# Entry into the routed experts: register reads a batch earlier, rows of tile 0 turned inside the shared experts, its up products ahead of the last down product

### What does this kernel compute?

```python
# x: (16, 256, 512); TOP_K = 2 of E = 8 experts, I = 352, shared experts 704 wide
x = x + tanh(g_xattn) * xattn(layernorm(x), ctx, ctx)      # stages one and two of the kernel
h = layernorm(x)                                           # 4096 rows of 512
probs = softmax(h @ gate_w.T)
routing_weights, selected = top_k(probs, 2)                # then divided by their sum
out = (silu(h @ shared_gate.T) * (h @ shared_up.T)) @ shared_down.T
g = einsum('nh,eih->nei', h, expert_gate)
u = einsum('nh,eih->nei', h, expert_up)
y = einsum('nei,ehi->neh', silu(g) * u, expert_down)
out = out + einsum('neh,ne->nh', y, combine)               # combine: the two weights of a row, else 0
x = x + tanh(g_ffn) * out
```

### What does the change do?

TensorE's four register reads of tiles 0 and 1 move from behind the last shared down product to step NS - 6 of the shared loop. Tile 0 is turned in step NS - 2, and ScalarE and VectorE split it between that shared step and the last one. Tile 1 is turned ahead of the down product of step NS - 2, as before. The up products of tile 0 and the turning of tile 2 go ahead of the last shared down product, and the splits of tile 2 and h of tile 0 move forward on their engines. The helper functions move up in the text unchanged and are cut here. The arithmetic stays the same.

```diff
@@ ScalarE @@
             for n in range(NS):
                 silu_shared(n)
                 high_shared(n)
+                if n == NS - 2:
+                    for k in range(2):
+                        act.wait_ge(split_store[k], 8 * (NM - KEPT))
+                    xe_high_of(0, 0)
...
-            for k in range(2):
-                act.wait_ge(split_store[k], 8 * (NM - KEPT))
-            act.wait_ge(experts_ready, 1)
-            xe_high_of(0, 0)
             xe_high_of(1, 1)
             silu_routed(0, 0)
+            xe_high_of(2, 0)
             for j in range(NJ):
                 k = j % 2
                 if j + 1 < NJ:
                     silu_routed(j + 1, 1 - k)
-                if j + 2 < NJ:
+                if j >= 1 and j + 2 < NJ:
                     xe_high_of(j + 2, k)
@@ VectorE @@
                 if b >= 1 and r in (3, 4):
                     acc_of(b - 1, r - 3)
...
-            xe_low_of(0, 0)
+                if n == NS - 2:
+                    xe_low_of(0, 0)
+
             xe_low_of(1, 1)
+            h_routed(0, 0)
+            xe_low_of(2, 0)
             for q in range(2):
                 acc_of(B - 1, q)
-            h_routed(0, 0)
             for j in range(NJ):
                 k = j % 2
                 if j + 1 < NJ:
                     h_routed(j + 1, 1 - k)
-                if j + 2 < NJ:
+                if j >= 1 and j + 2 < NJ:
                     xe_low_of(j + 2, k)
@@ TensorE @@
-            for n in range(NS + 2):
-                if n < NS:
-                    up_shared(n)
-                if n == 4:
-                    rank_in_tile()
-                if n == NS:
-                    pe.wait_ge(experts_ready, 1)
-                if n >= NS:
-                    turn_x(n - NS, n % 2)
-                if n >= 2:
-                    down_shared(n - 2)
...
-            pe.wait_ge(h_pad, 1)
-            pe.wait_ge(chunk_low, NM)
-            for j in range(2):
-                look_up_buffer(j)
-                look_up_needed(j)
-            up_routed(0, 0)
+            for n in range(NS + 2):
+                if n < NS:
+                    up_shared(n)
+                if n == 4:
+                    rank_in_tile()
+                if n == NS - RS:
+                    pe.wait_ge(experts_ready, 1)
+                    for j in range(2):
+                        look_up_buffer(j)
+                        look_up_needed(j)
+                if n == NS - 2:
+                    turn_x(0, 0)
+                if n == NS:
+                    turn_x(1, 1)
+                if n == NS + 1:
+                    pe.wait_ge(h_pad, 1)
+                    pe.wait_ge(chunk_low, NM)
+                    up_routed(0, 0)
+                    turn_x(2, 0)
+                if n >= 2:
+                    down_shared(n - 2)
+
             for j in range(NJ):
                 k = j % 2
                 if j + 1 < NJ:
                     up_routed(j + 1, 1 - k)
                 if j + 2 < NJ:
                     look_up_buffer(j + 2)
-                    turn_x(j + 2, k)
+                    if j:
+                        turn_x(j + 2, k)
                 turn_h(j, k)
```

More of the change, by code:

```diff
@@ L1178, in _ @@
                 act.wait_ge(s, 16 * B)
[L1179 to L1189, removed]
             def silu_routed(j, k):
@@ L1213, in y_of @@
                                scale=slots[:, j, 1:2].bitcast(F32)).then_inc(y_ready, 1)
-            for k in range(2):
-                act.wait_ge(split_store[k], 8 * (NM - KEPT))
-            act.wait_ge(experts_ready, 1)
-            xe_high_of(0, 0)
+            for n in range(NS):
+                silu_shared(n)
+                high_shared(n)
+                if n == NS - 2:
+                    for k in range(2):
+                        act.wait_ge(split_store[k], 8 * (NM - KEPT))
+                    xe_high_of(0, 0)
+                for m in range(KEPT, NM):
+                    if store_step(m) == n:
+                        store_split(m)
+                if n == 2:
+                    exponentials()
+                for m in range(NM):
+                    if chunk_step(m) == n:
+                        chunk_high_of(m)
             xe_high_of(1, 1)
             silu_routed(0, 0)
+            xe_high_of(2, 0)
             for j in range(NJ):
@@ L1374, in chunk_low_of @@
                 dve.tensor_tensor(low, raw, high.bitcast(F32), ALU.subtract).then_inc(chunk_low, 1)
[L1376 to L1387, removed]
             def h_routed(j, k):
@@ L1403, in xe_low_of @@
                                          in1=x_ps[:, :], op0=ALU.mult, op1=ALU.add).then_inc(xe_low, 1)
-            xe_low_of(0, 0)
+            first_expert()
+            for n in range(NS):
+                b, r, _ = of_step(n)
+                h_shared(n)
+                if n in routing:
+                    routing[n]()
+                low_shared(n)
+                for m in range(NM):
+                    if chunk_step(m) == n:
+                        chunk_low_of(m)
+                if b >= 1 and r in (3, 4):
+                    acc_of(b - 1, r - 3)
+                if n == NS - 2:
+                    xe_low_of(0, 0)
             xe_low_of(1, 1)
+            h_routed(0, 0)
+            xe_low_of(2, 0)
             for q in range(2):
                 acc_of(B - 1, q)
-            h_routed(0, 0)
             for j in range(NJ):
@@ L1523, in turn_x @@
                 mm.then_inc(xe_made, 1)
-            for s in keep["shared_loaded"]:
-                pe.wait_ge(s, 16)
-            for n in range(NS + 2):
-                if n < NS:
-                    up_shared(n)
-                if n == 4:
-                    rank_in_tile()
-                if n == NS:
-                    pe.wait_ge(experts_ready, 1)
-                if n >= NS:
-                    turn_x(n - NS, n % 2)
-                if n >= 2:
-                    down_shared(n - 2)
             def turn_h(j, k):
@@ L1587, in down_routed @@
                 mm.then_inc(down_made, 1)
-            pe.wait_ge(h_pad, 1)
-            pe.wait_ge(chunk_low, NM)
-            for j in range(2):
-                look_up_buffer(j)
-                look_up_needed(j)
-            up_routed(0, 0)
+            for s in keep["shared_loaded"]:
+                pe.wait_ge(s, 16)
+            for n in range(NS + 2):
[19 more added lines that the diff above has]
+                    down_shared(n - 2)
             for j in range(NJ):
```

### Where does the old version spend its time?

How to read it: one execution, slowest core, us unless ns; L and a number is a source line. 1 busy time by engine, 2 the same in 40 slices (tenths; PEclk the granted TensorE clock), 3 DMA queues, 4 the chain that set the end, 5 groups by cost and what they waited for, 6 DMA issues and landing times.

```text
span 1092.6 us, 21090 instructions
## 1 busy us (share of the span) xinstructions
PE 1038.0 (95%) x6586; PEld 938.6 (86%) x6586; DVE 574.5 (53%) x1092; ACT 479.9 (44%) x922; POOL 576.1 (53%) x533
## 2 busy tenths in 40 slices
PE   6999999799999998899999999989999999999995
PEld 5899988799889996788999999978888888888884
DVE  6666775367777776476555555433333333333331
ACT  3343445454565554344444444334444444444442
POOL 7889882477766766107775000124554455545442
PEclk9999999899999999799999999999999999999998
DMA  9998883468667759836588999668798998865554
GB/s 352 379 328 297 297 310 104 142 221 313 237 242 252 266 218 374 316 105 193 183 273 287 332 324 328 211 185 238 192 222 223 227 207 192 191 112 99 103 100 58
DMA packets 102676, 252.21 MB, mean 231 GB/s; under 512 B 13089, under 2 KB 21921, under 8 KB 101825
## 3 DMA queue, kind: packets, MB, share of 16 engines
q1 hardware_dynamic: 65760, 160.97, 43.4%
q0 software_dynamic: 24864, 64.46, 25.1%
q10 hardware_dynamic: 11968, 25.69, 6.5%
HBM read 146.34 MB, written 104.73 MB: 230 GB/s over the span
## 4 chain that ended last, share of the span: by engine, by line
PE 52%; DVE 3%; issue 1%; ACT 1%; DMA 0%; POOL 0%; POOLq 0%; DVEq 0%; ACTq 0%
PE mm_ps L1569 17%; PE mm_ps L1494 13%; PE mm_ps L1584 10%; PE mm_ps L1506 6%; PE x_ps L1522 3%; PE h_ps L1543 2%; DVE h L1347 0%; DMA out_dram<-pair,slots 0%; ACT L1149 0%; DVE acc L1368 0%; ACT a_split L1158 0%; DVE xt L1402 0%; DVE a_split L1357 0%; DVE experts_f L1326 0%; DVE ring L1374 0%
## 5 line engine op out<-in xcount | busy, mean ns | idle before, releaser
L1569 PE MATMUL mm_ps<-ring,xt 128*128 x1136 | 196.2, 325 | 3.6 <-issue 2.3
L1569 PEld LDWEIGHTS mm_ps<-ring,xt 128*128 128x128 f32 x1136 | 187.1, 190 | 11.1 <-issue 4.8
L1494 PEld LDWEIGHTS mm_ps<-xt,ring 128*128 128x128 f32 x1408 | 183.8, 193 | 10.6 <-issue 1.9
L1494 PE MATMUL mm_ps<-xt,ring 128*128 128x256 f32 x1408 | 186.3, 285 | 1.5 <-PEq L552 0.9
L1392 DVE SCALAR_TENSOR_TENSOR h<-silu,mm_ps 128x352 f32<-128x352 f32 x71 | 37.0, 521 | 235.1 <-ACT silu L1194 235.1
L929 PE MATMUL y_ps<-ring 128*128 128x512 f32 x384 | 120.3, 426 | 2.1 <-DVE ring L819 1.3
L1584 PE MATMUL mm_ps<-ring,ht_split 128*128 (+1 forms) x426 | 117.7, 411 | 2.8 <-issue 0.5
L1471 POOL DMA_INDIRECT out_dram<-pair,slots x36 | 57.3, 1591 | 85.0 <-ACT pair L1212 52.2
L1506 PE MATMUL mm_ps<-ring,a_split 128*128 128x512 f32 x352 | 98.2, 397 | 3.5 <-DVE a_split L1357 3.5
L1584 PEld LDWEIGHTS mm_ps<-ring,ht_split 128*128 128x128 f32 (+1 forms) x426 | 76.2, 188 | 29.4 <-issue 17.9
L472 PE MATMUL w_ps<-ring 128*128 128x512 f32 x384 | 98.4, 406 | 2.8 <-ACT w_out L271 2.6
(11 more groups left out here) (188 smaller groups left out, 1909.0 us busy)
## 6 DMA issues: line engine op xcount, KB each, us to landing
ring<-expert_s SPq DMA_DIRECT2D x36, 640.0 KB, 5.5
x_in<-x_dram SPq DMA_DIRECT2D x32, 512.0 KB, 6.1
xt_s<-xt_split SPq DMA_DIRECT2D x32, 512.0 KB, 2.9
xt<-xt_s SPq DMA_DIRECT2D x32, 512.0 KB, 6.0
ring<-shared_s SPq DMA_DIRECT2D x4, 2112.0 KB, 10.0
pair<-gu_dram SPq DMA_DIRECT2D x24, 352.0 KB, 4.9
ct_in<-ctx_t_dram SPq DMA_DIRECT2D x16, 512.0 KB, 6.2
c_in<-ctx_dram SPq DMA_DIRECT2D x16, 512.0 KB, 4.3
```

What stands on the lines that cost most here:

```text
L1494: mm = pe.matmul(gu_shared(k, side), ring[:, at:at + P], xt[b % 2][:, :, p, c * P:(c + 1) * P], start=(c == 0 and p == 0), stop=(c == KC - ...
L1569: mm = pe.matmul(gu_routed(k, side), xt[k][:, 0, p, c * P:(c + 1) * P], ring[:, bass.ds(r * EXW + at, INT)], start=(c == 0 and p == 0), st ...
```

### How fast was the old version?

| | before |
|---|---|
| median of 3 runs | 1098.07 us (1097.27 to 1099.77) |
| profiled execution: time, span | 1094.37 us, 1092.6 us |
| TensorE busy (matmul / weight load) | 1038.0 us (95%) / 938.6 us (86%) |
| VectorE, ScalarE, GpSimd busy | 574.5, 479.9, 576.1 us |
| routed up products, L1569 | 1136 matmuls, 196.2 us |
| shared up products, L1494 | 1408 matmuls, 186.3 us |
| routed down products, L1584 | 426 matmuls, 117.7 us |

### What happened to the run time?

Run time stayed within half a per cent, down by 0.48%.

| | before | after |
|---|---|---|
| median (20 runs each) | 1096.95 us (1092.19 to 1099.77) | 1090.65 us (1087.16 to 1094.84) |
| ratio to before | 1 | 0.9952, 95% interval 0.9938 to 0.9966 |
| profiled execution, span | 1092.6 us | 1089.4 us |

The kernel became faster by 0.48%, which is 5.3 us of 1096.95. The two medians lie further apart, 6.3 us, which is within the interval (3.7 to 6.8 us). The median of before was measured again beside the new kernel and came out 1.1 us under the 1098.07 us from which the prediction started.

What follows compares the result with a forecast made beforehand. TensorE was taken to bound the kernel where the change acts. Savings of 1.1 and 1.3 us (waits), 1.7 us (clock) and 1.0 us (reads) sum to 5.1 us, giving 1093.0 us, range 1090.8 to 1095.8 us.

Steps and rivals of the forecast that it cites:

- The waits for the one PSUM bank of the turned rows: Routed entry: TensorE waits on VectorE before tile 1's turning (1.1 us) and tile 2's up products (1.3 us); both go.
- The register reads: Gap of 2.3 us before the first routed up products; moved behind a shared up product, 1.0 us saved, 1.3 us exposed.
- The clock: TensorE's granted clock falls from 718 to 724 us, after the entry's gaps; with no long gap left, 1.7 us come back.
- the three gaps: TensorE's idle at the routed entry: before tile 1's turning 1.1, first up products 2.3, tile 2's up products 1.3 us.
- The gain reaches the end of the kernel: Routed stage: TensorE has hardly any gaps (2.5 of 308 us idle), so entry savings reach the end nearly whole.
- The way to the other side: Shared stage: reads stall TensorE in full, the clock falls there, tile 0's split delays the last steps 3 us; 1099 us.

### Why was the prediction right, and the points where its picture was thin?

The forecast was a gain of 5.1 us, from 1098.07 to 1093.0 us, in a range of 1090.8 to 1095.8 us. The measured gain is 0.48% (interval 0.34 to 0.62%), 5.3 us of the 1096.95 us that the kernel before took beside it. The median of 1090.65 us itself lies 0.15 us under the range; the kernel before was measured 1.1 us faster the second time, and the two medians lie 6.3 us apart. The gain is what was forecast, and it was sized well.

The main cause of the measured outcome: TensorE, which bounds this part, no longer stands idle at the entry into the routed tiles, and its clock no longer falls there. The same work, from the down product of step 87 of the shared experts to the turning of h of tile 1, took 34.65 us before and 29.21 us after, 5.44 us less. Its two halves were measured apart: with the four register reads moved alone it took 32.00 us (2.65 us less), with the new order of turnings and up products alone 31.71 us (2.94 us less). Each of these is read from one trace. Over 10 runs each, the whole kernel took 0.9988 of the time before with the first (interval 0.9970 to 1.0005) and 0.9965 with the second (0.9944 to 0.9987), which fits both but by itself shows only the second.

- **The waits for the one PSUM bank of the turned rows, forecast 1.1 + 1.3 us: right.** The change turns tile 0 two steps earlier, tile 1 one down product earlier (it did not stay in its place) and tile 2 ahead of the last down product. With only the reads moved both waits were still there (1.09 and 1.32 us), in both kernels with the new order neither was. Tile 0's rows were split by ScalarE and VectorE between two shared steps without holding up TensorE, as forecast. This half of the change measured 2.94 us, 0.5 us over the two waits as the forecast sized them. Counted from the start of the work ahead of each wait to the start of the work behind it, the waits cost 1.25 and 1.56 us, since in the profile products that follow each other without a gap overlap by about 0.2 us. With 0.11 us from a shorter gap at the reads that gives the 2.94 us but for 0.02 us.
- **The register reads, forecast 1.0 us saved and 1.3 us still exposed: right in size, 1.15 us saved and 1.14 us exposed, and in part by luck.** With constants in place of the reads the gap of 1.14 us vanished and the stretch shrank by another 1.41 us, which shows whose gap it was. The forecast took the 1.3 us without working them out. It only said that the queue "can cover part"; what it rests on is where TensorE's sequencer stands. At the old place it had just waited for VectorE and was hardly ahead of the array: the reads ran from 715.0 to 717.7 us and the array was out of work at 715.9 us (another 0.5 us of that gap came after the last read, and what filled them isn't shown). At the new place they ran from 697.3 to 700.8 us and the array had work to 699.75 us. The chance in it: at the new place three of the four loads were stretched (0.92, 0.44 and 0.59 us against 0.30 us for an undisturbed one), and with the reads four steps later, where only the first was longer (0.49 us), the gap was 0.32 us at the same lead.
- **The clock, forecast 1.7 us back: right, 1.6 us.** The 32 up matmuls of tiles 0 and 1 took 6.94 us with a granted clock down to 0.50 (of the two levels of 1.2 and 2.4 GHz the lower one), and 5.35 us once the reads were moved, with the clock at 1.00. The forecast laid the fall to the three gaps together. The runs are sharper: with the two waits of 1.1 and 1.3 us in place and the reads gone it did not fall, and with the waits gone and a gap of 2.18 us left by the reads it did (16 matmuls in 4.31 us instead of 2.75 us). So in these traces the 1.6 us go with the long gap that the reads left. They are no fixed price of such a gap: behind a wait of 2.4 us for VectorE early in the shared stage the clock fell in seven of the eight traces, at a cost of 1.5 us in the kernel before, and stayed full in one. How often the gap of the reads let the clock fall over all the runs of the kernel before isn't shown. The Trainium skill, page "TensorE: Matmul & The Clock Gate", section "Part 1: The HAM clock gate (the "warmup" mystery)", describes a gate that passes half or all of the clock pulses by how busy TensorE has lately been; the rows 0.50 and 1.00 agree with it.
- **The gain reaches the end of the kernel: right.** TensorE stays nearly without gaps in the routed loop (from 742 to 1050 us it sat idle 3.4 us ahead of the down products, 2.5 us before the change), and the 5.44 us of the entry stand in the 20 runs each as a gain of 5.3 us (3.7 to 6.8 us). The pair of traces shows only 3.2 us, since the third stage began about 1 us later and the routed loop took 1.4 us longer in the second one; kernels with the same loop spread over 343.92 to 345.46 us there.
- **The way to the other side did not come, but it is real.** It said that the reads could stall TensorE in full in the shared stage and drop the clock there. With four reads it did not happen (1.14 us, clock 1.00). Nor did the split of tile 0 delay the last shared steps: TensorE has no gap there. With each read made twice the stall did come: a gap of 3.93 us, the clock at 0.50 for over 4 us, the stretch back at 34.26 us and the whole kernel at 1.0000 of the time before.

### What carries over to other kernels?

A read of a value into a register on TensorE's queue cost the sequencer about 0.65 to 0.7 us here, one after the other, and up to 0.9 us on average where loads were stretched (four in 3.5 us). Put such reads where the sequencer is far ahead of the array, and never right behind a wait for another engine; a lead of 2.5 us covered all but 0.32 us of four reads in one trace and all but 1.14 us in another. Keep single gaps of TensorE short as well: here two of 1.1 and 1.3 us cost no clock, while one of 2.2 us also cost 1.6 us of clock, though not every gap of that length did. And where a single buffer passes between TensorE and two other engines, start its next use while a long product is still to run.

### What did the runs show of the hardware that was not expected?

- Loads of a register by TensorE's sequencer took 0.30 us at the median (in the kernel before, 71 loads of the buffer's number took 295 to 659 ns, with a median of 301 ns), but single ones took up to 1.02 us. The first load of the series for tiles 0 and 1 was longer in all seven traces that have it, 0.48 to 0.94 us. With the reads in step NS - 2 the DMA queues stood still (a DMA share of 0.00 from 711 to 713 us), and three of the loads took 0.29 to 0.31 us, the first still 0.49 us; in the changed kernel, with the reads in step NS - 6, the share was 0.84 to 1.02, and three of the four took 0.44 to 0.92 us. Whether DMA traffic stretches the loads was not tried. The Trainium skill, page "DMA: Bandwidth & Descriptors", section "Latency and other measured facts", gives a floor of about 600 ns for tensor_load; the median of 0.30 us here lies under it, and the measurement decides, though a whole read with its check comes to 0.65 us.
- A wait of 2.4 us in the shared stage, alike in all eight traces, was followed by a falling clock in seven of them and by a full clock in one (the kernel with each read made twice), which made that kernel's first shared steps 1.5 us shorter.
- The sequencer was ahead of the array by 16 matmuls and their 16 weight loads: the first read began at 697.3 us, the product ahead of it at 697.70 us.
